# First pair of tiles taken tile by tile, xg in four block loads on two queues, fewer warm-up matmuls

**Profiler page.** The page is one execution under the profiler, slowest core; times in us unless marked ns, Lnnn a source line. Parts: engine busy times, 40 slices in busy tenths (PEclk is TensorE's granted clock), DMA queues, the critical chain, the costliest instruction groups (busy, mean ns, idle before and its releaser), DMA issues.

```text
span 399.6 us, 4893 instructions
## 1 busy us (share of the span) xinstructions
PE 393.8 (99%) x1840; PEld 326.6 (82%) x1840; DVE 339.0 (85%) x384; ACT 197.9 (50%) x168; POOL 50.8 (13%) x143
## 2 busy tenths in 40 slices
PE   8999999999999999999999999999999999999996
PEld 7888888888888888888888888888888888888884
DVE  3999988888776988889976999889886999889884
ACT  4554543643637655454483355455481455475520
POOL 3185413632500000000000100000000100000000
PEclk9999999999999999999999999999999999999999
DMA  7958564874626997545556697635663996525202
GB/s 256 411 204 311 215 261 159 318 261 165 231 105 235 285 410 284 198 168 206 216 195 226 147 364 278 265 105 212 221 259 151 232 372 239 210 105 215 102 0 105
DMA packets 16134, 88.91 MB, mean 222 GB/s; under 512 B 1856, under 2 KB 1856, under 8 KB 6976
## 3 DMA queue, kind: packets, MB, share of 16 engines
q1 hardware_dynamic: 15120, 80.48, 53.6%
q0 software_dynamic: 704, 7.34, 6.9%
q10 hardware_dynamic: 288, 0.79, 0.7%
HBM read 84.41 MB, written 7.34 MB: 230 GB/s over the span
## 4 chain that ended last, share of the span: by engine, by line
PE 90%; DVE 5%; DMA 3%; issue 1%; ACT 0%; SPq 0%; ACTq 0%; DVEq 0%
PE acc L597 28%; PE acc L598 28%; PE acc L601 28%; DMA raw<-xg 2%; PE acc L706 1%; PE acc L701 1%; PE acc L702 1%; DMA X<-xn 1%; PE acc L687 1%; DVE bn L441 1%; DVE aL L423 1%; DVE hL L465 1%; DVE vf L478 1%; DVE aL L435 1%; DVE xc L456 0%
## 5 line engine op out<-in xcount | busy, mean ns | idle before, releaser
L597 PE MATMUL acc<-aH,V 128*128 128x512 f32 x448 | 176.8, 395 | 0.0
L598 PE MATMUL acc<-aH,V 128*128 128x512 f32 x448 | 175.4, 391 | 0.0
L308 ACT ACTIVATE aH<-raw 128x2048 fp32r<-128x2048 f32 (+1 forms) x67 | 118.1, 1762 | 70.4 <-PE acc L601 70.0
L423 DVE TENSOR_TENSOR aL<-raw,aH 128x2048 fp32r<-128x2048 f32 (+1 forms) x67 | 139.3, 2095 | 9.5 <-ACT aH L308 9.5
L601 PE MATMUL acc<-aL,V 128*128 128x512 f32 x448 | 128.4, 391 | 0.2 <-DVE aL L423 0.2
L601 PEld LDWEIGHTS acc<-aL,V 128*128 128x128 f32 x448 | 84.0, 188 | 18.9 <-DVE aL L423 0.6
L597 PEld LDWEIGHTS acc<-aH,V 128*128 128x128 f32 x448 | 84.2, 188 | 17.6 <-issue 0.2
L598 PEld LDWEIGHTS acc<-aH,V 128*128 128x128 f32 x448 | 84.2, 188 | 17.3
L312 ACT ACTIVATE aH<-S 128x2048 fp32r<-128x2048 f32 x24 | 46.1, 1919 | 48.6 <-PE acc L601 31.0
L429 DVE TENSOR_TENSOR aL<-S,aH 128x2048 fp32r<-128x2048 f32 x24 | 54.9, 2289 | 11.9 <-ACT aH L312 11.9
L412 DVE TENSOR_TENSOR S<-raw 128x1024 f32<-128x1024 f32 x24 | 29.4, 1226 | 4.5 <-DMA raw<-adj 2.2
(11 more groups left out here) (62 smaller groups left out, 264.2 us busy)
## 6 DMA issues: line engine op xcount, KB each, us to landing
raw<-adj SPq DMA_DIRECT2D x64, 1024.0 KB, 5.0
X<-xn SPq DMA_DIRECT2D x16, 256.0 KB, 5.4
w2s<-w SPq DMA_DIRECT2D x16, 256.0 KB, 2.8
raw<-xg SPq DMA_DIRECT2D x3, 1024.0 KB, 6.3
out<-res POOLq DMA_DIRECT2D x3, 1024.0 KB, 8.4
res<-xt POOLq DMA_DIRECT2D x1, 1024.0 KB, 7.6
out<-res SPq DMA_DIRECT2D x4, 256.0 KB, 2.5
raw<-xg ACTq DMA_DIRECT2D x1, 512.0 KB, 6.8
```

Source lines behind the costliest of these rows:

```text
L308: nc.scalar.activation(high_of(g)[:, 0:blocks], raw_of(c)[:, 0:blocks], ACT.Copy).then_inc(aH_ready, 2)
L423: nc.vector.tensor_tensor(low_of(g)[:, 0:blocks], raw_of(c)[:, 0:blocks], high_of(g)[:, 0:blocks].bitcast(f32), ALU.subtract).then_inc(aL_ ...
L597: nc.tensor.matmul(acc[:, bank], weights[0], high_of(g)[:, b], start=first, stop=False)
L598: return nc.tensor.matmul(acc[:, bank], weights[1], high_of(g)[:, b], start=False, stop=False)
```

**Timings so far.**

- median of 3 runs: 401.47 us (401.31 to 402.89)
- profiled execution, time / span: 401.42 us / 399.6 us
- PE busy: 393.8 us (99%)
- DVE busy: 339.0 us (85%)
- ACT busy: 197.9 us (50%)
- POOL busy: 50.8 us (13%)
- granted TensorE clock, mean: 0.998
- DMA read and written: 84.41 MB and 7.34 MB, 230 GB/s over the span

**Reference program.**

```python
h = relu((x - mean) / sqrt(var + 1e-5))           # layer norm of x [4096, 256], then relu
support = concat((adj @ h, adj, x_gnn), axis=1)    # adj [4096, 4096], x_gnn [4096, 256]
out = x + support @ weight + bias                  # weight [256 + 4096 + 256, 256]
```

**Change tried.** The first pair of tiles (pair 0) is loaded in two DMAs, one for each tile, on the queues of SP and ScalarE. Moments, centring, transposes, relu, low part and projection of pair 0 are done for each tile in turn, the transposes of its tiles in two different banks. The four blocks of xg come in four DMAs: 1 and 3 on SP's queue, 0 and 2 on ScalarE's; the second pair of x moves from SP's queue to ScalarE's, behind the table load. On ScalarE the relu of pair 0 now stands ahead of the high part of w3 and of the deviation; on VectorE the low part of h of pair 0 stands ahead of the reciprocal, and the moments of pair 1 ahead of the low part of the first half of xg. Warm-up matmuls go from 10 to 8 and from 2 to 1.

```diff
-WARMUP = 10
-WARM_GAP = 2
+WARMUP = 8
+WARM_GAP = 1
@@ sync
-            load_x(0)
+            sp.dma_start(X[:, 0, 0], xn[0, :, 0]).then_inc(x00_loaded, 16)
             sp.dma_start(w3raw, w3).then_inc(w3_loaded, 16)
-            load_x(1)
+            sp.dma_start(raw[:, 0, 1], xg[0, :, 1]).then_inc(xg_loaded[0], 16)
+            sp.dma_start(raw[:, 0, 3], xg[0, :, 3]).then_inc(xg_loaded[1], 16)
             load_w2(0)
-            sp.dma_start(raw[:, 0, 2:4], xg[0, :, 2:4]).then_inc(raw_loaded[0], 16)
             load_chunk(1)
@@ scalar
+            act.dma_start(X[:, 0, 1], xn[0, :, 1]).then_inc(x_loaded[0], 16)
             act.dma_start(w1raw, w1).then_inc(w1_loaded, 16)
-            act.dma_start(raw[:, 0, 0:2], xg[0, :, 0:2]).then_inc(xg_half_loaded, 16)
+            act.dma_start(raw[:, 0, 0], xg[0, :, 0]).then_inc(xg_loaded[0], 16)
             act.wait_ge(eps_ready, 1)
             nc.scalar.activation(warm[:], eps[:], ACT.Sqrt, bias=eps[:]).then_inc(warmed, 1)
+            act.dma_start(X[:, 1], xn[1]).then_inc(x_loaded[1], 16)
+            act.dma_start(raw[:, 0, 2], xg[0, :, 2]).then_inc(xg_loaded[1], 16)
 ...
+            def h_high_first():
+                act.wait_ge(hT00_ready, 1)
+                nc.scalar.activation(hH[:, 0, :, 0:P], hT[0][:, :, 0:P], ACT.Relu).then_inc(hH00_ready, 1)
+                act.wait_ge(hT_ready, 1)
+                nc.scalar.activation(hH[:, 0, :, P:2 * P], hT[1][:, :, P:2 * P], ACT.Relu).then_inc(hH_ready, 1)
 ...
             nc.scalar.activation(w1H[:], w1raw, ACT.Copy).then_inc(w1H_ready, 1)
-            deviation(0)
+            h_high_first()
             act.wait_ge(w3_loaded, 16)
             nc.scalar.activation(V[:, :, PAIRS, 0, :], w3raw, ACT.Copy).then_inc(w3H_ready, 1)
-            h_high(0)
+            deviation(0)
             xg_high(0)
             xg_high(1)
@@ vector
+            def centre_first():
+                dve.wait_ge(x00_loaded, 16)
+                nc.vector.bn_stats(bn[:, 0, 0, :], X[:, 0, 0]).then_inc(bn00_ready, 1)
+                dve.wait_ge(x_loaded[0], 16)
+                nc.vector.bn_stats(bn[:, 0, 1, :], X[:, 0, 1]).then_inc(bn_ready, 1)
+                ...
+                nc.vector.bn_aggr(mv[:, 0, 0, :], bn[:, 0, 0, :]).then_inc(mv00_ready, 1)
+                ...
+                nc.vector.tensor_scalar(xc[:, 0, 0], X[:, 0, 0], mv[:, 0, 0, 0:1], None, ALU.subtract).then_inc(xc00_ready, 1)
+                ...                       # the same two for tile 1
-            moments(0)
-            centre(0)
+            centre_first()
             dve.wait_ge(w1H_ready, 1)
             nc.vector.tensor_tensor(w1L[:], w1raw, w1H[:].bitcast(f32), ALU.subtract).then_inc(w1L_ready, 1)
+            h_low_first()                 # low part of h, tile by tile
             invert(0)
-            h_low(0)
+            moments(1)
             xg_low(0)
-            moments(1)
             centre(1)
             v_full(0)
             xg_low(1)
@@ tensor
+            def transpose_first():
+                for k, ready, done in ((0, xc00_ready, hT00_ready), (1, xc_ready, hT_ready)):
+                    pe.wait_ge(ready, 1)
+                    for f in range(FH):
+                        last = nc.tensor.transpose(hT[k][:, f, k * P:(k + 1) * P], xc[:, 0, k, f * P:(f + 1) * P], ident[:])
+                    last.then_inc(done, 1)
 ...
-            transpose(0)
+            transpose_first()
```

More of the change, by code:

```diff
@@ L139, in build @@
         raw_loaded = [sem(f"raw_loaded{i}") for i in range(4)]
-        xg_half_loaded, res_loaded = sem("xg_half_loaded"), sem("res_loaded")
+        xg_loaded = [sem(f"xg_loaded{i}") for i in range(2)]
+        res_loaded = sem("res_loaded")
+        x00_loaded, bn00_ready, mv00_ready, xc00_ready = sem("x00_loaded"), sem("bn00_ready"), sem("mv00_ready"), sem("xc00_ready")
+        hT00_ready, hH00_ready, hL00_ready = sem("hT00_ready"), sem("hH00_ready"), sem("hL00_ready")
         ident_zero, ident_ready, warmed = sem("ident_zero"), sem("ident_ready"), sem("warmed")
@@ L172, in raw_in @@
         def raw_in(eng, c):
-            eng.wait_ge(raw_loaded[place(c)], 16 * sum(place(d) == place(c) for d in range(c + 1)))
+            eng.wait_ge(raw_loaded[place(c)], 16 * sum(place(d) == place(c) for d in range(1, c + 1)))
         def last_fast(p):
@@ L315, in xg_high @@
                 b = slice(2 * half, 2 * half + 2)
[L316 to L319, removed]
+                act.wait_ge(xg_loaded[half], 32)
                 nc.scalar.activation(aH[:, 0, b], raw[:, 0, b], ACT.Copy).then_inc(aH_ready, 1)
@@ L442, in moments @@
                 last.then_inc(bn_ready, 1)
+            def centre_first():
[3 more added lines that the diff above has]
+                nc.vector.bn_stats(bn[:, 0, 1, :], X[:, 0, 1]).then_inc(bn_ready, 1)
+                dve.wait_ge(bn00_ready, 1)
+                nc.vector.bn_aggr(mv[:, 0, 0, :], bn[:, 0, 0, :]).then_inc(mv00_ready, 1)
+                dve.wait_ge(mv00_ready, 1)
+                nc.vector.tensor_scalar(xc[:, 0, 0], X[:, 0, 0], mv[:, 0, 0, 0:1], None, ALU.subtract).then_inc(xc00_ready, 1)
+                dve.wait_ge(bn_ready, 1)
+                nc.vector.bn_aggr(mv[:, 0, 1, :], bn[:, 0, 1, :]).then_inc(mv_ready, 1)
+                dve.wait_ge(mv_ready, 1)
+                nc.vector.tensor_scalar(xc[:, 0, 1], X[:, 0, 1], mv[:, 0, 1, 0:1], None, ALU.subtract).then_inc(xc_ready, 1)
             def centre(s):
@@ L466, in h_low, with h_low_first @@
                                                op0=ALU.max, op1=ALU.subtract).then_inc(hL_ready, 1)
+            def h_low_first():
+                for k, high, done in ((0, hH00_ready, hL00_ready), (1, hH_ready, hL_ready)):
+                    n = slice(k * P, (k + 1) * P)
+                    dve.wait_ge(high, 1)
+                    nc.vector.scalar_tensor_tensor(out=hL[:, 0, :, n], in0=hT[k][:, :, n], scalar=0.0,
+                                                   in1=hH[:, 0, :, n].bitcast(f32), op0=ALU.max, op1=ALU.subtract)\
+                        .then_inc(done, 1)
             def v_full(s):
@@ L682, in transpose @@
                 pe.wait_ge(xc_ready, s + 1)
-                if s >= 2:
-                    pe.wait_ge(hL_ready, s - 1)
+                pe.wait_ge(hL_ready, max(s - 1, 1))
                 for f in range(FH):
@@ L692, in project @@
                 b = s % 2
-                pe.wait_ge(hH_ready, s + 1)
                 if s == 0:
+                    pe.wait_ge(hH00_ready, 1)
                     pe.wait_ge(w1L_ready, 1)
+                else:
+                    pe.wait_ge(hH_ready, s + 1)
                 if s >= 2:
@@ L699, in project @@
                     nodes = slice(k * P, (k + 1) * P)
+                    if s == 0 and k == 1:
+                        pe.wait_ge(hH_ready, 1)
                     for f in range(FH):
@@ L702, in project @@
                         nc.tensor.matmul(vP[b][:, k], hH[:, b, f, nodes], w1L[:, f, :], start=False, stop=False)
-                    if k == 0:
+                    if s == 0 and k == 0:
+                        pe.wait_ge(hL00_ready, 1)
+                    else:
                         pe.wait_ge(hL_ready, s + 1)
```

**Estimate beforehand.** TensorE, busy 393.8 of 399.6 us, was taken as the bound. First sum 0.6 us earlier, some 0.2 us perhaps lost to a wait, net 0.5 us: 401.47 - 0.5 = 400.97, say 400.9 us, range 400.0 to 402.1.

**Outcome.** Change in run time: +0.3%.

| | before | after |
|---|---|---|
| median | 401.46 us (401.28 to 402.89, 22 runs) | 402.87 us (402.14 to 403.88, 22 runs) |
| profiled execution, time / span | 401.42 / 399.6 us | 403.88 / 401.8 us |
| PE busy | 393.8 us | 393.5 us |

The ratio is 1.003, 95% interval 1.0022 to 1.0039: the changed kernel is slower by 1.4 us. That lies within 0.5% but outside the range on record, and on the other side. The profiled execution of after is the longest of its 22, so its span stands 0.8 us further from before than the medians do.

A forecast was written before the change was run, and what follows sets the result against it.

The forecast's parts named there:

- TensorE is bound from its first xg matmul on: TensorE runs almost gaplessly from 9.17 us; gain at most what comes off the xg sums' start, plus a few tenths.
- The removed warm-up matmuls cost nothing: Start of TensorE: the removed warm-up matmuls lie in time in which it waits for x anyway.
- The projection of pair 0 ends near 7.7 us: TensorE's start: tile-wise loading lets relu begin about 1 us earlier and should end pair 0's projection near 7.7 us.
- The high part of w3 moves back by 0.4 us and GpSimd ends near 8.1 us: ScalarE, behind both relus: high part of w3 at 6.1 to 6.7 us, not 5.66 to 6.29; GpSimd ends near 8.1, not 7.65.
- The two blocks of xg have less data ahead of them, and their high part starts at 7.5 us: High part of xg runs from 7.5 to 8.6 us, so the first sum starts near 8.6 us, 0.6 us earlier.
- The other side: Second x landing at 10.5 us: VectorE's moments delay xg's low part to 12.5 us; 403 us. Slower by over 0.5%: 0.05.

**Why the prediction missed.**

The main cause: the loads of the changed kernel, as they lie on the two queues, bring the first half of xg and the second pair of x later than before. With all loads put back as before and everything else of the change kept, the kernel took 401.80 us (ratio 1.0001 to the kernel before, 0.9991 to 1.0011); the kernel before with the new loads alone took 402.80 us (ratio 1.0036, 1.0021 to 1.005), like the changed kernel's 402.87 us. In the profiled execution TensorE's matmuls with the low part of xg started at 12.45 instead of 11.09 us.

- *TensorE is bound from its first xg matmul on, so what counts is when that starts and what waits follow in the next microseconds.* Right. That matmul started at 10.36 instead of 9.17 us, a later wait for VectorE added 0.43 us, and 1.33 us of it were left at 18 us, against 1.4 us between the medians.
- *The removed warm-up matmuls cost nothing.* Nothing speaks against it. The granted clock of the changed kernel is given as 1.00 up to its first sums and behind, and the kernel with the old order of work, the old warm-up matmuls and the new loads took the same time (402.80 against 402.87 us). The four transposes of pair 0 took 1.06 us instead of 0.66, but they did so too with the old warm-up matmuls and the new loads. The warm-up matmuls were not put back alone anywhere, so what they do in the variants whose clock fell is open.
- *The projection of pair 0 ends near 7.7 us.* Too early: 8.60 us. w1, now behind the tile of x on ScalarE's queue, landed at 5.4 instead of 4.3 us, and its low part was what TensorE waited for. It was not what set the start of the sums.
- *The high part of w3 moves back by 0.4 us and GpSimd ends near 8.1 us.* It moved by 0.84 us (6.50 against 5.66), GpSimd ended at 8.51 us. ScalarE had waited for w1 until 5.44 us, so the relus began at 5.97, 0.6 us earlier than before and not 1 us. In the changed kernel this would still have left the sums a start near 8.6 us; with the loads of before it was dearer: GpSimd ended at 9.08, ScalarE with the first half of xg at 9.27, and the sums started at 9.41 us.
- *The two blocks of xg have less data ahead of them, and their high part starts at 7.5 us.* This is the step that failed. It started at 9.16 us, 1.85 us of ScalarE's time spent waiting. The premise does not hold as it stands: block 0 had a tile of x and w1 ahead of it on its queue, 0.39 MB, where the first half of xg had only w1 before, 0.26 MB. What is less is the data up to the end of the load, 0.66 against 0.79 MB. And the step did not count what runs beside it: block 0, 0.26 MB, took 7.5 us from issue to landing, where the first half had taken 6.8 us in the kernel before, with 0.52 MB.
- *The other side: a second pair of x that lands at 10.5 us makes 403 us, by way of VectorE's low part.* This came about, and the sum had taken the pair to be in time. It landed at 10.5 us and the low part ended at 12.40 us, against 12.5 in the forecast. TensorE's matmuls with the low part started 1.36 us late, not most of 2.2, because before the low part had been ready at 10.29 us for a start at 11.09. What the forecast did not see is that xg came late at the same time. The sums started 1.19 us late for that reason, and the low part added only 0.43 us on top. Each of the two costs most of it by itself. VectorE's order of work puts the start at 12.45 us for the late pair alone; and with the pair in time (6.9 us) and the high part of xg at 9.21 us the kernel still took 402.56 us, against 401.63 us for the kernel before. That 403 lies so near to 402.87 us is in part luck. The range ended at 402.1 us and left this case out, though the trace of before showed ScalarE waiting for both halves of xg.

Why do these loads land late? With SP's later loads (block 3, w2, the first chunk of adj) held back until blocks 0 and 1 (the first half of xg) were in, block 0 landed at 7.8 instead of 9.2 us and the second pair of x at 8.5 instead of 10.5, with not a line changed on ScalarE's queue. From 6 to 7 us ScalarE's queue then moved 0.33 MB instead of 0.17 MB. The Trainium skill, DMA: Bandwidth & Descriptors, section Queues, rings and completion order, says that each DMA engine takes turns between the queues it has work for, packet by packet, and that the queues of SP and ScalarE are rings on the same 16 engines. By that rule a load moved to the other queue is not out of the way. The trace of the changed kernel agrees: from 7 to 8 us SP's queue moved 95 packets and ScalarE's 90, 0.17 and 0.16 MB; from 9 to 10 us it was 89 and 79 packets, but 0.31 and 0.13 MB, as SP's packets were the larger ones.

Sharing is not the whole of it. By 7.0 us ScalarE's queue had moved 0.63 MB in the changed kernel, nearly all of the 0.66 MB up to the end of block 0, and yet block 0 had landed only at 9.2 us, when that queue had moved 1.02 MB. So the last of the block came behind parts of later loads; which, and why, no row shows. Counting the data ahead gives the earliest landing and not the landing.

No single line carries the loss. With pair 0 of x in one DMA again it stayed (403.47 us), with the second pair back on SP's queue too (402.56 us), with xg in two halves it grew (405.32 us), and splitting pair 0 alone, on top of the loads of before, gave 404.03 us. In all four a part of the executions also had a fallen clock; where it stayed at 0.998 or more they took 402.4 and 402.7, 402.1 to 402.6, 404.9 (one execution) and 401.8 to 402.9 us. Each time another of the loads that are needed first became the last to land.

What stays open: why the DMA is slow at the start, in every kernel. From 6 to 8 us it moved 221 GB/s in the trace of before and 307 in that of after, from 4.5 to 6 us 249 and 152, against 425 to 432 from 8 to 10 us. Landing times are those of one profiled execution each, and the same loads gave 9.2 us in one kernel and 10.1 in another. So how much of the 1.4 us that block 0 gained with SP's loads held back is the sharing, how much a milder slow stretch (271 instead of 160 GB/s from 5 to 6 us) and how much chance, is not shown.

**What to carry to other kernels.**

While the DMA engines are busy (here a share of 0.86 or more in each microsecond from 2 to 12 us of the changed kernel), the order of the loads is one budget over both queues: rank the loads by when they are needed, and count all that is in flight beside one, not only what is ahead of it in its queue. When two operands of one stage both come late, the delays overlap, and curing one of them brings little: look at what the other would leave. A load may be cut in pieces on two queues only if its consumer, who waits for all of them, does not thereby wait for the slower one. Getting one operand 0.85 us earlier was worth nothing here while the next one on the path came 1.2 us later.

**What the runs showed of the hardware.**

A short wait at the start can cost TensorE's clock, and not every time. With pair 0 of x split and the other loads as before, TensorE stood still for 3.20 us ahead of 11.35 us; the granted clock was still 1.00 for its first matmuls, then 0.50 (1.2 of 2.4 GHz) from 13 to 15 us, and the 128x512 matmuls followed each other every 0.43 us instead of 0.23. From 12 to 16 us the clock was 0.65, 0.50, 0.50 and 0.64 in this execution, which makes 0.35 + 0.50 + 0.50 + 0.36 = 1.7 us lost on top of the wait (an estimate). Of twelve executions the eight with a mean clock of 0.994 to 0.996 took 403.8 to 405.1 us, the four at 1.000 took 401.8 to 402.9.

The length of the wait alone does not say whether the clock falls. With xg in two halves TensorE stood still for 1.79 us ahead of 10.47 us, and the clock was at 0.55 from 11 to 12 us and at 0.50 from 12 to 14 us; in the changed kernel it stood still for 1.77 us ahead of 10.36 us, and the clock stayed at 1.00. One of the 22 executions of the changed kernel had a mean clock of 0.995, and two of 14 executions of the kernel before, taken beside one of the variants, had 0.994 and 0.996 and took 405.2 and 404.0 us.

Two queues with work got nearly the same number of packets and not the same number of bytes: 89 and 79 packets, but 0.31 and 0.13 MB, from 9 to 10 us of the changed kernel:

```profile
q1 hardware_dynamic: 89, 0.31, 75.3%
q10 hardware_dynamic: 79, 0.13, 34.9%
```
